# A convolution kernel whose output stores move from SyncE's queue to ScalarE's

**Profiler page.** One profiled execution on the slowest core, in us unless ns is written; L12 is line 12 of the kernel. 1 busy time (PEld: TensorE's weight loads), 2 busy tenths in 40 slices (PEclk: granted clock), 3 DMA queues, 4 the chain that ended last, 5 costly groups with the idle time before them and its releaser, 6 DMA issues.

```text
span 587.4 us, 11738 instructions
## 1 busy us (share of the span) xinstructions
PE 579.9 (99%) x3800; PEld 520.4 (89%) x3801; DVE 474.6 (81%) x745; ACT 272.3 (46%) x521; POOL 0.2 (0%) x4
## 2 busy tenths in 40 slices
PE   7999999999999999999999999999999999999997
PEld 3799999999999999999999999999999999999996
DVE  5588888888888888888888888888888888888885
ACT  2354454454454454454454454454454454454441
POOL 0000000000000000000000000000000000000000
PEclk9999999999999999999999999999999999999999
DMA  6899999999999999999999999999999999999943
GB/s 241 240 389 416 417 416 416 403 389 393 402 365 408 382 389 382 395 389 387 384 400 374 392 388 393 380 391 393 383 394 384 398 384 380 391 385 386 402 162 143
DMA packets 73304, 218.86 MB, mean 373 GB/s; under 512 B 7376, under 2 KB 24016, under 8 KB 73296
## 3 DMA queue, kind: packets, MB, share of 16 engines
q1 hardware_dynamic: 73296, 218.76, 97.6%
HBM read 151.42 MB, written 67.31 MB: 372 GB/s over the span
## 4 chain that ended last, share of the span: by engine, by line
PE 96%; DVE 1%; DMA 1%; ACT 0%; issue 0%; DVEq 0%
PE psz L233 19%; PE psy L268 15%; PE psy L270 15%; PE psy L269 15%; PE psz L232 10%; PE psz L230 10%; PE psz L231 10%; DMA t_stage<-filters_reversed 1%; DMA nets<-networks 0%; DVE angle L359 0%; PE psz L224 0%; DMA filters_reversed<-grow 0%; DVE nearly L376 0%; DVE partly L371 0%; ACT hidden L298 0%; DVE whole L367 0%
## 5 line engine op out<-in xcount | busy, mean ns | idle before, releaser
L320 ACT CAST z_hi<-psz 128x512 fp32r<-128x512 f32 x256 | 150.2, 587 | 290.9 <-PE psz L233 290.9
L411 DVE TENSOR_TENSOR z_lo<-psz,z_hi 128x512 fp32r<-128x512 f32 x256 | 176.4, 690 | 82.9 <-ACT z_hi L320 82.9
L428 DVE SCALAR_TENSOR_TENSOR y_out<-x_side,bias_bc,psy 128x512 f32<-128x512 f32 x256 | 190.1, 743 | 14.6 <-PE psy L270 0.5
L233 PE MATMUL psz<-t_raw,x_raw 128*128 128x128 f32 x1024 | 196.7, 273 | 0.0
L230 PE MATMUL psz<-t_hi,x_hi 128*128 128x256 f32 x512 | 175.5, 343 | 0.5 <-DVE t_lo L436 0.5
L268 PE MATMUL psy<-z_hi,t_hi 128*128 128x512 f32 x384 | 162.2, 422 | 0.0
L233 PEld LDWEIGHTS psz<-t_raw,x_raw 128*128 128x128 f32 x1024 | 158.9, 191 | 0.0
L270 PE MATMUL psy<-z_lo,t_hi 128*128 128x512 f32 x384 | 150.7, 392 | 0.0
L269 PE MATMUL psy<-z_hi,t_lo 128*128 128x512 f32 x384 | 149.9, 390 | 0.0
L232 PE MATMUL psz<-t_hi,x_lo 128*128 128x256 f32 x512 | 144.9, 283 | 0.0
L231 PE MATMUL psz<-t_lo,x_hi 128*128 128x256 f32 x512 | 144.1, 282 | 0.0
(11 more groups left out here) (27 smaller groups left out, 39.7 us busy)
## 6 DMA issues: line engine op xcount, KB each, us to landing
x_raw<-x_dram SPq DMA_DIRECT2D x128, 512.0 KB, 8.2
x_side<-x_turned_dram SPq DMA_DIRECT2D x128, 512.0 KB, 9.1
out_dram<-y_out SPq DMA_DIRECT2D x128, 512.0 KB, 7.4
t_stage<-filters_reversed SPq DMA_DIRECT2D x63, 256.0 KB, 8.7
nets<-networks SPq DMA_DIRECT2D x1, 258.0 KB, 2.8
t_stage<-filters_reversed SPq DMA_DIRECT2D x2, 128.0 KB, 4.0
filters_reversed<-grow SPq DMA_DIRECT2D x1, 192.0 KB, 2.0
decay_sb<-decay SPq DMA_DIRECT2D x1, 128.0 KB, 2.6
```

What stands on the lines that cost most here:

```text
L233: return pe.matmul(ps[:, 0:H], raw, t_raw[:, c, f, :], start=False, stop=True)
L320: nc.scalar.copy(z_hi[:, s, :, a, :], psz[:, s, a, :, :]).then_inc(z_hi_done, 1)
L411: nc.vector.tensor_tensor(z_lo[:, s, :, a, :], psz[:, s, a, :, :], z_hi[:, s, :, a, :].bitcast(F32), ALU.subtract).then_inc(z_lo_done, 1)
L428: nc.vector.scalar_tensor_tensor(out=y_out[:, q, a, :, :], in0=x_side[:, side_slot(q), a, :, :], scalar=scale, in1=psy[:, s, a, :, :], op0 ...
```

**Timings so far.**

| what | before |
|---|---|
| time, median of 3 runs (lowest to highest) | 589.17 us (589.04 to 589.83) |
| profiled execution: time / span | 589.23 us / 587.4 us |
| PE busy | 579.9 us, 99% |
| DVE busy | 474.6 us, 81% |
| ACT busy | 272.3 us, 46% |
| granted TensorE clock, mean | 0.999 |
| DMA queue q1, share of 16 engines | 97.6% |
| DMA volume and rate | 218.86 MB, 373 GB/s |
| store of y, issue to landing | 7.4 us, 128 stores of 512 KB |

**Reference program.**

```python
hx = _implicit_filter(z, Xw1, ..., t, deltas)      # (1, 256, 64)
hy = _implicit_filter(z, Yw1, ..., t, deltas)
k = jnp.einsum('ijk,imk->ijmk', hx, hy)[0]         # outer product
k = jnp.transpose(k, (2, 0, 1))
k_f = jnp.fft.rfft2(k, s=(512, 512)) / 512
u_f = jnp.fft.rfft2(x, s=(512, 512))               # x: (4, 64, 256, 256) f32
y = jnp.fft.irfft2(u_f * k_f, s=(512, 512))[..., :256, :256]
out = y + x * bias[:, None, None]
```

**Change tried.** The stores of y are issued by ScalarE, on its own queue. Each is the last thing in ScalarE's round q, behind a wait for y of pair q. SyncE keeps its wait for y_done and issues the loads alone.

```diff
@@ @block.sync
-            def store_y(i, q):
-                channel = TURN * i + q // 2
-                dst = out[bass.ds(channel, 1), q % 2, :, :].rearrange("o p e -> p (o e)")
-                sp.dma_start(dst, y_out[:, q, :, :, :].rearrange("p a k j -> p (a k j)")).then_inc(y_stored[q], 16)
...
                     sp.wait_ge(y_done, 2 * PAIRS * i + 2 * q + 2)
-                    store_y(i, q)
                     if not last:
                         load_x(i + 1, q)
@@ @block.scalar
+            def store_y(i, q):
+                act.wait_ge(y_done, 2 * PAIRS * i + 2 * q + 2)
+                channel = TURN * i + q // 2
+                dst = out[bass.ds(channel, 1), q % 2, :, :].rearrange("o p e -> p (o e)")
+                act.dma_start(dst, y_out[:, q, :, :, :].rearrange("p a k j -> p (a k j)")).then_inc(y_stored[q], 16)
...
                         split_x(i, q + 2)
                     if not last or q + 1 < PAIRS:
                         evacuate(i, q + 1)
+                    store_y(i, q)
```

**Effect.** Slower: a run takes 10.3% more time than it did.

| | before | after |
|---|---|---|
| time, median of 4 runs (lowest to highest) | 589.14 us (589.04 to 589.83) | 650.19 us (649.92 to 650.58) |
| ratio to before, 95% interval | | 1.1033 [1.1020, 1.1046] |
| span of the profiled execution | 587.4 us | 648.1 us |
| PE / DVE / ACT busy | 579.9 / 474.6 / 272.3 us | 594.4 / 462.8 / 259.9 us |
| granted TensorE clock, mean | 0.999 | 0.999 |

The account below looks back on a forecast made before the run. TensorE was taken to bound the kernel before; the change adds a VectorE-ScalarE ring of 9.89 us against 8.78, 1.11 us for each of 64 channels, 71 us, put at 73 with hand-offs on 589.2: 662 us, 8 in 10 between 622 and 692.

Parts of the forecast that it names:

- TensorE bounds the loop before the change: Main loop: TensorE's work is 96% of the chain, 4.39 us a pair, with no VectorE or ScalarE wait reaching it.
- splitting the queues gains nothing by itself: Loads and stores: long transfers off TensorE's path, SyncE having nothing late to give back; a separate store queue alone saves nothing.
- The wait in ScalarE's program closes a ring with VectorE: ScalarE's round: casts begin only after y_out ends, giving a serial ring, y_out to store to cast to subtractions to y_out.
- The way to the other side: ScalarE's sequencer passes the waiting store, or TensorE's 4.39 us a pair hides a shorter ring; about 589 us, faster 0.03.
- The other half of that rival: VectorE-ScalarE ring: shorter than the rows say, still hidden by TensorE's 4.39 us a pair; about 589 us; no separate chance.
- The ring is 4.53 us in a round without the taps' casts: Odd pair: 0.16 to issue, 0.35 issue, 0.62 x_hi, x_lo and two z_lo at 0.60 each, 1.60 both y_out.
- Taps: Even pair: t_hi and t_raw ahead of x_hi add 0.83 us to the ring, making 5.36 us.
- 1.11 us more for each of 64 channels: Two rounds of the loop: 9.89 us against 8.78, 71 us over all channels, 73 with uncounted hand-offs.
- TensorE will wait for a tenth of its time, the lag averaging over two rounds: TensorE, nearly a pair ahead, averages slack over two rounds; waits for x_lo or z_lo about a tenth of its time.
- If the issue is hidden from ScalarE: Store issue on ScalarE: if it does not hold the engine, ring 9.19 us, time about 615 us; no separate chance.
- the low side of the range: Whole kernel: range from 622 us, 8 chances in 10 up to 692; hidden-issue case about 615 us.
- The issue holds the engine for 0.35 us: Store issue in ScalarE's round: a 0.35 us term of the ring, after 0.16 us from y_out's end to the issue.

**Why the prediction was right, and where a term was off.**

The main cause: a round is the work on one pair of images, two rounds are a channel, and eight a turn of the loop. y_out is VectorE's last step of a round. With the store at the end of ScalarE's round, ScalarE waits for the present y_out, issues the store, and only then casts the operands (x_hi, t_hi) that VectorE needs to go on. The two engines form a serial ring of 9.69 us for the two rounds of a channel, where TensorE needs 8.78, and of 39.18 us for a turn of the loop, where TensorE needs 35.13: 4.05 us more in each of 15 turns, the 61 us.

It takes two things together. With the wait alone (stores left on SyncE) the kernel took 589.66 us and the ring 8.61 us a channel, just hidden. With the store issued by ScalarE a round later, when no wait is left in front of it, it took 589.81 us. With both, but the issue ahead of the wait, 590.21 us. Only with the issue behind the wait does it take 650.19 us: the issue moves the next cast from 0.03 us after y_out's end to 0.58 us after it, 0.55 us a round and 1.08 a channel by the rows (9.69 less 8.61), and the ring had 0.17 us a channel to spare in these rows, 0.1 over a whole turn by an estimate.

- *TensorE bounds the loop before the change, and splitting the queues gains nothing by itself.* Right. TensorE was 96% of the chain that ended last. With the stores on ScalarE's queue, but issued a round later so that the ring is open, the ratio to before was 1.0003 [0.9994, 1.0013], though the loads then took a little longer to land (those of the image, x_raw, 9.1 us from issue, 8.2 before). The Trainium skill, page "DMA: Bandwidth & Descriptors", section "Issuing engines are not separate DMA queues", says that transfers started by different engines run on the same 16 DMA engines, and that issuing from several saves only the sequencer's time. The trace agrees: the page before has one hardware queue with 97.6% of the engines' time, the page after has two with 69.1% and 25.3%.
- *The wait in ScalarE's program closes a ring with VectorE.* Right. VectorE's waits for t_hi and x_hi, absent before, are 158.7 us after, and ScalarE's for y_out 360.5 us. The way to the other side, ScalarE passing its waiting store, did not happen: in all rounds shown the cast starts after the issue, and ScalarE's first cast waited for y_out 125 times (62 and 63) in the 128 rounds. The other half of that rival, a ring short enough to hide behind TensorE, is what the wait alone gives.
- *The ring is 4.53 us in a round without the taps' casts, 5.36 with them, 9.89 for two.* Measured 4.43, 5.26 and 9.69 in the rounds shown. Two terms were off against each other. The two instructions of y_out took 1.60 us together in the row read from before, but 1.40 us in the ring, though one of them takes the same in both kernels (743 and 741 ns, the means on the pages). Before, TensorE's last product of the pair ended at 304.68 us by this row, and the second y_out began at 304.73, so that the 1.60 us had a wait of 0.20 in it:

```profile
304.29 0.39 PE L270 MATMUL psy<-z_lo,t_hi 128*128 128x512 f32 x1
```

  In the ring TensorE is ahead. From y_out's end to x_lo the forecast had 0.16 + 0.35 + 0.62 = 1.13 us, and it took 1.23, since there are 0.05 us between issue and cast and 0.03 between cast and subtraction, and 0.01 us more each ahead of the issue and in it. Taps (0.83) and the three subtractions (1.80) were right. The longer rounds of a turn (5.62 and 5.32 us) were not in the sum.
- *1.11 us more for each of 64 channels, and 73 us in all: 662 us.* Measured 61 us, 650.19. The direction and the cause were right, the size 12 us too large, and that it was no further off is partly luck, as errors of both signs met. Over 128 rounds the y_out was 26 us too much (0.20 us each), the hand-offs 13 us too little (0.10 us each), and the two longer rounds of each turn (0.42 us) 6 us too little in 15 turns. The last four channels, outside the loop, cost nothing where the sum had 4 us, and 2 us had been added for hand-offs.
- *TensorE will wait for a tenth of its time, the lag averaging over two rounds.* Close. It idled 8% in the stretch from 100 to 500 us (91.68 to 92.07 us busy in each 100), and waited for x_lo 61 times, once a channel, 0.75 us on average.
- *If the issue is hidden from ScalarE, the ring is 9.19 us and the time about 615 us.* Wrong. With the wait but no issue in the ring the kernel took 589.66 us. This is the same mis-sized y_out, which with the first hand-off (0.16 us forecast, 0.03 measured) made 9.19 us of a ring that is 8.61 us. One is 0.41 us above TensorE's 8.78 and gives 26 us, the other is below it and gives nothing; the low side of the range thus rested on a wrong sum.
- *The issue holds the engine for 0.35 us.* Its row was right (0.36), but in place the issue costs 0.55 us of the ring, and a second one in the same place cost 0.51 us by the times. 0.17 us pass from y_out's end to the row's start, where a bare wait takes 0.03, and 0.05 us from its end to the cast. The forecast had the first gap as a hand-off (0.16) and not as part of the issue, which is why it left it in the ring without an issue. The Trainium skill, page "Perfetto Trace Analysis", section "DMA Instruction — HWDGE (DVE, Sync)", says that the profiler reports such an instruction from the moment its semaphores are satisfied to the moment the sequencer is free for the next one. The trace agrees on the end: the cast follows 0.05 us behind it. The gap ahead of the row is for the most part not the wait but the address, as the last section shows.

**What to carry to other kernels.**

Before putting a DMA issue on a computing engine, ask what its wait makes that engine late for: a wait for another engine's last result, ahead of work that this engine needs next, closes a ring, and the ring's length is to be compared with the pace of the bounding engine, over a whole turn of the loop and not in busy shares (ScalarE was busy 46% before). Put the issue where its data has been ready for a round, or ahead of the wait: here that took 589.81 and 590.21 us against 650.19. When a ring is summed from rows of a trace, take each term at its free length: a row of several instructions may hold a wait for the engine that bounds now and won't bound then.

**What the runs showed of the hardware that was not expected.**

ScalarE's wait for y_out by itself delays the next cast hardly at all: the cast started 0.03 us after y_out's end. With a DMA issue between them it is 0.58 us, of which the issue's row shows 0.36.

Most of the 0.17 us ahead of that row is the address of the store. Where the channel is the loop's variable, the sequencer first runs two short instructions of the store's line, 120 times in the program (ns, shortest, median and longest):

```profile
L321 ACTq FUSED_REGOPS  x120: 37/44/57, 28.7 to 611.0; - x120
L321 ACTq MOVE out_dram<-y_out x120: 29/29/29, 28.8 to 611.1; - x120
```

The last eight stores, behind the loop, have a fixed address and neither of the two. In the changed kernel one of them begins 0.03 us after y_out's end, and the cast 0.42 us after it:

```profile
619.27 1.40 DVE L430 SCALAR_TENSOR_TENSOR y_out<-x_side,bias_bc,psy 128x512 f32<-128x512 f32 x2
620.70 0.35 ACTq L321 DMA_DIRECT2D out_dram<-y_out  x1
621.09 0.62 ACT L298 CAST t_hi<-t_stage 128x512 fp32r<-128x512 f32 x1 [2.68 <-DVE y_out L430]
```

The round before it, without taps, took 4.28 us (614.99 to 619.27) and not 4.43. So in this ring an issue costs 0.55 us with a computed address and 0.39 with a fixed one. SyncE's issue of a load behind the same wait also starts 0.16 us after y_out's end (312.88 against 312.72), with the same two instructions ahead of it.

Each of two issues of 256 KB takes as long (0.36 and 0.34 us) as one of 512 KB (0.36): the length doesn't follow the bytes. Whether it follows the packets is open, as both sizes have 144 packets an issue. On ScalarE the row was steady, 0.34 to 0.40 us in all 128 issues of the changed kernel; on SyncE, in the kernel before, the issue of the same store took from 0.33 to 1.78 us.
